# Layer-1 attention regrouped by four heads, on a new timetable

**Trace summary.** One profiled execution on the slowest core, in us unless ns is written; L12 is line 12 of the kernel. 1 busy time (PEld: TensorE's weight loads), 2 busy tenths in 40 slices (PEclk: granted clock), 3 DMA queues, 4 the chain that ended last, 5 costly groups with the idle time before them and its releaser, 6 DMA issues.

```text
span 414.1 us, 6353 instructions
## 1 busy us (share of the span) xinstructions
PE 340.2 (82%) x2337; PEld 237.8 (57%) x2337; DVE 282.0 (68%) x777; ACT 196.0 (47%) x352; POOL 22.3 (5%) x42
## 2 busy tenths in 40 slices
PE   5678788677999999669963999996927789997896
PEld 5556525556566457455532655675624547985786
DVE  3767543676667355944999678679799777555655
ACT  3558734386865334544511339996214265224100
POOL 7000000000000000008200000002000000000000
PEclk9969969898999999858986899999976599998999
DMA  8720000000233110003110210000000000000001
GB/s 244 160 56 2 2 0 2 0 2 2 76 132 116 40 50 0 1 2 147 59 51 2 101 52 1 0 2 0 2 0 0 2 0 2 0 2 25 27 0 52
DMA packets 15733, 14.64 MB, mean 35 GB/s; under 512 B 4756, under 2 KB 13400, under 8 KB 15704
## 3 DMA queue, kind: packets, MB, share of 16 engines
q1 hardware_dynamic: 14840, 13.20, 10.2%
q10 hardware_dynamic: 864, 1.05, 0.8%
HBM read 13.13 MB, written 1.11 MB: 34 GB/s over the span
## 4 chain that ended last, share of the span: by engine, by line
PE 50%; DVE 25%; ACT 15%; issue 6%; DMA 3%; SPq 0%; DVEq 0%; ACTq 0%
PE psum L568 9%; PE psum L386 8%; PE psum L745 7%; PE psum L578 4%; DVE seli L1349 3%; DVE sel L1346 3%; DVE qnT L1352 2%; PE psum L490 2%; DVE feat L1199 2%; DVE feat L1201 2%; PE psum L670 2%; PE psum L493 2%; ACT srow L959 2%; PE psum L645 2%; PE psum L656 2%
## 5 line engine op out<-in xcount | busy, mean ns | idle before, releaser
L568 PE MATMUL psum<-hT,gup 128*128 128x512 f32 x128 | 64.4, 627 | 0.0
L578 PEld LDWEIGHTS psum<-downg,act_sb 128*128 128x128 f32 x256 | 34.6, 200 | 27.5 <-DVE act_sb L1312 17.0
L917 ACT ACTIVATE t_sb<-psum,gub 128x512 f32<-128x512 f32 x32 | 22.0, 687 | 54.6 <-PE psum L568 33.1
L578 PE MATMUL psum<-downg,act_sb 128*128 128x128 f32 x256 | 35.8, 286 | 11.9 <-DVE act_sb L1312 11.9
L568 PEld LDWEIGHTS psum<-hT,gup 128*128 128x128 f32 x128 | 23.5, 203 | 20.1 <-issue 20.0
L745 PE MATMUL psum<-ewg,hm 128*128 128x128 f32 x256 | 33.4, 285 | 0.8 <-DVE hm L1449 0.7
L745 PEld LDWEIGHTS psum<-ewg,hm 128*128 128x128 f32 x256 | 31.4, 196 | 4.2 <-issue 2.2
L386 PE MATMUL psum<-ident,xn 128*128 128x128 f32 x64 | 13.4, 363 | 21.0 <-issue 10.4
L1449 DVE SCALAR_TENSOR_TENSOR hm<-psum,hT 128x512 f32<-128x512 f32 x32 | 21.7, 688 | 12.7 <-PE psum L745 11.0
L844 ACT ACTIVATE featT<-psum 128x512 f32<-128x512 f32 (+1 forms) x48 | 23.7, 526 | 12.9 <-PE psum L386 12.5
L386 PE MATMUL psum<-ident,feat 128*128 128x128 f32 x160 | 27.3, 310 | 1.8 <-ACT featT L844 1.8
(11 more groups left out here) (195 smaller groups left out, 626.6 us busy)
## 6 DMA issues: line engine op xcount, KB each, us to landing
wb<-w_rows SPq DMA_DIRECT2D x16, 512.0 KB, 3.8
x_sb<-in_L_attn_x_dram SPq DMA_DIRECT2D x4, 256.0 KB, 6.2
gup<-_L_ffn_gate_up_proj_dram SPq DMA_DIRECT2D x1, 1024.0 KB, 6.4
out_dram<-x_sb SPq DMA_DIRECT2D x4, 256.0 KB, 2.3
featT<-in_L_wmod_dram ACTq DMA_DIRECT2D x2, 384.0 KB, 3.5
downg<-in_L_ffn_down_proj_dram SPq DMA_DIRECT2D x1, 512.0 KB
ewg<-in_L_ffn_expert_W_dram SPq DMA_DIRECT2D x1, 512.0 KB
wqkv<-in_L_attn_w_kv_dram ACTq DMA_DIRECT2D x1, 128.0 KB, 5.0
```

The costliest lines, as they stand in the source:

```text
L568: filled(mm(ps, gup[:, e, c:c + I], hT[:, bcols(b, k)], start=True, stop=True), key)
L578: last = mm(sums[k][:, t * P:(t + 1) * P], act_sb[:, i % 2, t * P:(t + 1) * P], downg[:, b, e, :], start=False, stop=(e == E - 1), skip_gr ...
L917: freed(fn(t_sb[:, i % 2, :], ready(act, key), ACT.Gelu_apprx_sigmoid, bias=gub[:, 0, e:e + 1]), key)
```

**Old kernel.**

| what | value |
|---|---|
| time, median of 3 runs | 415.94 us (415.69 to 416.31) |
| the profiled execution: time / span | 416.14 us / 414.1 us |
| TensorE busy in products / in weight loads | 340.2 us (82%) / 237.8 us (57%) |
| VectorE, ScalarE, GpSimd busy | 282.0 us (68%), 196.0 us (47%), 22.3 us (5%) |
| mean granted TensorE clock | 0.909 |

**Reference program.**

```python
def _L1_attn_ref(x, Wq, bq, Wk, bk, Wv, bv, Wo, bo):
    ...
    B, T, D = x.shape
    H = N_HEADS
    ...
    q_norm = jnp.sum(jnp.abs(q), axis=-1)
    u = min(int(FACTOR * math.log(T)), T)
    _, index = jax.lax.top_k(q_norm, u)
    scores = jnp.einsum('bhqd,bhkd->bhqk', q, k) * scale
    causal = jnp.tril(jnp.ones((T, T), dtype=bool))
    scores = jnp.where(causal, scores, -jnp.inf)
    sel_scores = jnp.take_along_axis(scores, index[..., None], axis=2)
    sel_attn = jax.nn.softmax(sel_scores, axis=-1)
    sel_out = jnp.einsum('bhut,bhtd->bhud', sel_attn, v)
    attn_output = jnp.zeros_like(q)
    ...
    attn_output = attn_output.at[bI, hI, index].set(sel_out)
    out = attn_output.transpose(0, 2, 1, 3).reshape(B, T, D)
    return out @ Wo + bo
```

**Change tried.** The 544 picked rows (16 heads of 34) are laid out as four chunks of four heads with 32 queries each, and one small chunk of 32 rows with the two last queries of each head. Scores of a chunk contract over the 32 channels of its heads (a row group); values of the four chunks go to four column groups of one bank, transposed; one transposition brings them back, and the way back is again by column groups, in float32. Only the small chunk is split in two parts. Exponentials come in the order small, 0, 1, 2, 3. The timetable has marks inside each stage and offsets per engine, the other engines' steps wait for earlier stages, and the broadcast weights have two slots in place of three. In the functions from `scores` on, the diff shows the new lines and leaves the removed ones out.

```diff
-WSLOTS = 3
+WSLOTS = 2
...
-SLOTS = 8
-CHUNKS = -(-SEL // SLOTS)
-ROWS = CHUNKS * P
+OWN = 4
+SLOTS = P // OWN
+CHUNKS = H1 // OWN
+EXTRA = SEL - SLOTS
+RX = H1 * EXTRA
+ROWS = CHUNKS * P + RX
+PICKS = -(-SEL // 8)
+WIDE = P + OWN * EXTRA
+TURN = {CHUNKS: 0, 0: 1, 1: 2, 2: 3, 3: 4}
+ROW = {CHUNKS: 2, 0: 0, 1: 1, 2: 2, 3: 0}
...
+TIMES = {("A", 0): (9.87, 20.56, 31.26, 41.95, 52.65), ("B", 0): (50.02, 56.7, 63.38),
+         ("C", 0): (71.73, 79.46, 87.84), ("D", 0): (86.52, 100.91, 115.29, 128.51, 142.9),
+         ("A", 1): (52.74, 66.79, 80.84, 94.89, 108.94), ("B", 1): (121.53, 128.19, 139.88),
+         ("C", 1): (151.59, 155.8, 160.0), ("D", 1): (148.6, 166.19, 182.94, 199.82, 217.41),
...
+BEHIND = {("ACT", "A", 0): -0.2, ("DVE", "A", 0): 2.11, ("ACT", "B", 0): -0.78, ("DVE", "B", 0): 0.0, ("ACT", "C", 0): 0.0,
...
     def clock(self, key, at):
-        start, end = TIMES[key]
-        return start + at * (end - start) + sum(delay for place, delay in self.late[key] if place <= at)
-
-    def follow(self, stages):
-        agenda = [[self.clock(key, 0.0), n, stages[key[0]](key[1]), key]
+        marks = TIMES[key]
+        place = at * (len(marks) - 1)
+        n = min(int(place), len(marks) - 2)
+        return marks[n] + (place - n) * (marks[n + 1] - marks[n]) + sum(delay for start, delay in self.late[key] if start <= at)
+
+    def follow(self, engine, stages):
+        agenda = [[self.clock(key, 0.0) + BEHIND.get((engine, *key), 0.0), n, stages[key[0]](key[1]), key]
                   for n, key in enumerate(TIMES) if key[0] in stages]
+        waiting = {key: list(before) for key, before in BEFORE.items()}
         while agenda:
             entry = min(agenda, key=lambda a: a[:2])
+            open_stages = [e for e in agenda if e[3] in waiting.get(entry[3], ())]
+            if open_stages:
+                entry[0] = min(e[0] for e in open_stages) + 0.01
+                continue
+            waiting.pop(entry[3], None)
             at = next(entry[2], None)
             if at is None:
                 agenda.remove(entry)
             else:
-                entry[0] = self.clock(entry[3], at)
+                entry[0] = self.clock(entry[3], at) + BEHIND.get((engine, *entry[3]), 0.0)
...
-                    oh = onehot[:, t, :].bitcast(F32).rearrange("p (c w) -> p c w", c=CHUNKS)
-                    for j in range(NQ):
-                        last = mm(ps[Q * j:Q * (j + 1), 0:CHUNKS * Q], qv[:, b, t, Q * j:Q * (j + 1)],
-                                  oh[:, :, Q * j:Q * (j + 1)], start=(t == 0), stop=(t == TB - 1))
+                    oh = onehot[:, t, :].bitcast(F32)
+                    for n, w, at in ((P, P, 0), (OWN * EXTRA, OWN * EXTRA, CHUNKS * P)):
+                        for j in range(NQ):
+                            last = mm(ps[Q * j:Q * (j + 1), at and P:(at and P) + n], qv[:, b, t, Q * j:Q * (j + 1)],
+                                      oh[:, at + w * j:at + w * (j + 1)], start=(t == 0 and at == 0),
+                                      stop=(t == TB - 1), skip_group_check=True)
                 filled(last, ("gather", b))
...
                 yield 0.25, "MM", ()
                 moved(pe, ("gather", b))
                 for k in range(NBLK):
                     moved(pe, ("kT", b, k))
 
+                def scores(cs, k, until):
+                    for c in cs:
+                        ps = take("M", ("score", b, c, k), until)
+                        keys = slice(k * BLK, (k + 1) * BLK)
+                        if c == CHUNKS:
+                            ins = mm(ps[0:RX, :], qselx, kT[:, b, keys], start=True, stop=True)
+                        else:
+                            r = slice(Q * c, Q * (c + 1))
+                            ins = mm(ps, qsel[r, :], kT[r, b, keys], start=True, stop=True)
+                        filled(ins, ("score", b, c, k))
+
+                def turn_probs(c, until):
+                    pe.wait_ge(row_exp, b * (CHUNKS + 1) + TURN[c] + 1)
+                    rows = srow[:, ROW[c], :]
+                    if c == CHUNKS:
+                        ps = take("T", ("probx", b), until)
+                        for t in range(TB):
+                            last = nc.tensor.transpose(ps[:, t * RX:(t + 1) * RX], rows[0:RX, t * P:(t + 1) * P],
+                                                       ident[0:RX, 0:RX])
+                        filled(last, ("probx", b))
+                        return
                     for k in range(NBLK):
+                        transposes([rows[:, (k * TPB + t) * P:(k * TPB + t + 1) * P] for t in range(TPB)],
+                                   ("probT", b, c, k), until)
+
+                scores((CHUNKS,), 0, 0.29)
+                scores((CHUNKS,), 1, 0.3)
+                yield 0.3, "MM", ()
+                scores((0, 1), 0, 0.35)
+                yield 0.34, "T", ()
+                turn_probs(CHUNKS, 0.36)
+                yield 0.36, "MM", ()
+                scores((0, 1), 1, 0.41)
+                yield 0.39, "U", ()
+                moved(pe, ("probx", b))
+                ps = take("U", ("ox", b), 0.45)
+                for t in range(TB):
+                    last = mm(ps[0:RX, 0:D], probx[:, t, :], qv[:, b, t, D:2 * D], start=(t == 0), stop=(t == TB - 1))
+                filled(last, ("ox", b))
+                yield 0.45, "TT", ()
+                turn_probs(0, 0.5)
+                yield 0.48, "MM", ()
+                scores((2, 3), 0, 0.53)
+                yield 0.53, "TT", ()
+                turn_probs(1, 0.57)
+                yield 0.56, "MM", ()
+                scores((2, 3), 1, 0.62)
+                yield 0.65, "TT", ()
+                turn_probs(2, 0.7)
+                yield 0.72, "TT", ()
+                turn_probs(3, 0.76)
+                yield 0.77, "U", ()
+                ps = take("U", ("om", b), 0.8)
+                for c in range(CHUNKS):
                     for k in range(NBLK):
+                        moved(pe, ("probT", b, c, k))
+                for t in range(TB):
+                    for c in range(CHUNKS):
+                        last = mm(ps[Q * c:Q * (c + 1), 0:P], qv[:, b, t, D + Q * c:D + Q * (c + 1)], probT[:, c, t, :],
+                                  start=(t == 0), stop=(t == TB - 1), skip_group_check=True)
+                filled(last, ("om", b))
+                yield 0.81, "U", ()
+                moved(pe, ("om", b))
+                ps = take("U", ("o1", b), 0.85)
+                filled(nc.tensor.transpose(ps[:, 0:P], om, ident[:, :]), ("o1", b))
+
+                yield 0.86, "MM", [("logit", 1, b - 1)] if b else ()
+                moved(pe, ("ox", b))
+                moved(pe, ("o1", b))
+                pe.wait_ge(scat_ready, (b + 1) * (CHUNKS + 1))
                 for k in range(NBLK):
                     y = take("M", ("yT", b, k), 0.93)
+                    block = slice(k * BLK, (k + 1) * BLK)
+                    mm(y, oxhi, scat[0:RX, CHUNKS, block], start=True, stop=False, skip_group_check=True)
+                    mm(y, oxlo, scat[0:RX, CHUNKS, block], start=False, stop=False, skip_group_check=True)
                     for c in range(CHUNKS):
...
+
                 def penalty(c):
+                    if c == CHUNKS and b:
+                        ready(act, ("probT", b - 1, 2, NBLK - 1))
+                    if c == 0 and b:
+                        ready(act, ("probT", b - 1, 3, NBLK - 1))
+                    if c == 1 and b:
+                        ready(act, ("probT", b - 1, 1, NBLK - 1))
+                    if c == 2:
+                        ready(act, ("probx", b))
+                    if c == 3:
+                        ready(act, ("probT", b, 0, NBLK - 1))
+                    r = rows_of(c)
+                    fn(srow[r, ROW[c], :], iota_key[r, :], ACT.Relu, bias=farcol[r, b, c:c + 1], scale=FAR)\
                         .then_inc(row_pen, 1)
 
                 def soft(c):
+                    act.wait_ge(row_max, b * (CHUNKS + 1) + TURN[c] + 1)
+                    r = rows_of(c)
+                    fn(srow[r, ROW[c], :], srow[r, ROW[c], :], ACT.Exp, bias=rowst[r, 2, c:c + 1], scale=SCALE1,
+                       accum_out=rowst[r, 3, c:c + 1]).then_inc(row_exp, 1)
 
                 def turned(c):
+                    if b:
+                        ready(act, ("om", b - 1))
                     for k in range(NBLK):
                         ps = ready(act, ("probT", b, c, k))
+                        freed(fn(probT[:, c, k * TPB:(k + 1) * TPB, :].rearrange("p t w -> p (t w)"), ps,
                                  ACT.Copy), ("probT", b, c, k))
 
                 yield 0.23
                 act.wait_ge(far_ready, b + 1)
+                penalty(CHUNKS)
+                yield 0.26
                 penalty(0)
                 yield 0.28
                 penalty(1)
+                yield 0.3
+                soft(CHUNKS)
+                yield 0.36
+                ps = ready(act, ("probx", b))
```

(173 more changed lines are left out.)

82 lines of the change are left out of this document (14 added, 68 removed), and 16 rows, old and new, of tables (BEHIND, TIMES).

**Effect.** Change in run time: -4.7%.

The changed kernel takes 397.73 us (median of 4 runs, 396.06 to 402.32) against 416.12 us (415.69 to 416.64): ratio 0.9532, 95% interval 0.9504 to 0.956, so 18.4 us or 4.7% faster. The run of 402.32 us was disturbed and is not in the ratio.

A forecast was written before the change was run, and what follows sets the result against it. Layer-1 attention was taken as bound by different engines: ScalarE, closely followed by TensorE, in the first pass, TensorE in the second. 415.9 - 5.1 - 4.0 gave near 407 us, between 397 and 417; faster 0.79.

The forecast's parts named there:

- table loads: First pass, ScalarE: pairing chunk exponentials leaves three table round trips of five, 2 x 2.56 = 5.1 us less.
- the new order: Slower case: exponentials of chunk pairs stay apart, no table load saved; with other failures 417.5 us; slower overall 0.15.
- The saving of the second pass: Second layer-1 attention pass, TensorE: values save 3.1, scores 3.4, gather costs 2.5; net 4.0 us.
- the gather: Second pass, TensorE: instructions double from 64, which took 4.69 us, half only 8 columns wide; charged 2.5 us.
- the shorter way back: Given no saving of its own; left as reserve against the new order, with the shorter normalisation on VectorE.
- Values: Second pass, TensorE: 40 full products, 8.9 us, become 32 column-group products and eight full ones, 5.8 us; saves 3.1.
- the eight full products of the small chunk: Second pass, TensorE: the value products kept full, priced at 0.22 us each within the 5.8 us for values.
- Scores: Second pass, TensorE: ten products at 0.86 us, 8.6 us, take 5.2 if two row groups run at once; saves 3.4.

**Why the prediction had the direction and half of the size.**

I forecast 407 us, between 397 and 417: 5.1 us off for table loads in the first pass and 4.0 for TensorE in the second, with the new order as a risk that gains nothing. The kernel takes 397.7 us: faster as said, but with twice the gain, and inside the range by only 0.7 us, which is luck, as several terms were wrong in both directions.

Two steps failed. The saving of the second pass was mis-sized: it is 8.3 us (51.88 to 43.54) and not 4.0, above all because I charged the gather 2.5 us that it did not cost and put the shorter way back at nothing. And the gain of the order was put at nothing: with it the way from the first picks to the first selected queries is 5.6 us shorter, and the last layer's routing, with order and products together, 1.8 us. The table loads erred the other way, with 2.9 us measured for 5.1.

**The main cause of the 18.4 us is the pair of new products and new order; neither has any gain alone.** With the new products on the old timetable the kernel takes 417.15 us, with the old products on the new timetable 419.53, with both 397.73. The cheaper products show in the second pass under either timetable (51.88 us before, 43.38 and 43.54 after). But with the old timetable the profiled execution loses it elsewhere, against the changed kernel: 5.4 us up to the first selected queries, 7.0 from the second sample's normalisation to the second picks (45.57 against 38.56) and 6.3 in the last routing (23.40 against 17.11).

For the 7.0 us the runs show how. TensorE there idles 4.25 us ahead of the second sample's projections, and its granted clock over the stretch falls to 0.72 (0.81 in the changed kernel). In the kernel before it idled 2.00 us at this place, and the projections took 3.88 us:

```profile
285.21 1.31 PE L386 MATMUL psum<-ident,xn 128*128 128x128 f32 x8 [2.00 <-DVE xn L1171]
287.45 3.88 PE L609 MATMUL psum<-wqv,hT 128*128 128x256 f32 x16 [0.93 <-ACT hT L789]
```

In the changed kernel the first pass's values fill most of that gap. Filling the old order's gap with work that nothing reads, all else in the same order, gave a clock of 0.83 and 40.9 us for the stretch: 4.6 of the 7.0 us come back. That kernel took 414.41 us in all, and its interval (0.9928 to 1.0007 of the kernel before) overlaps that of the unfilled one (0.9974 to 1.0048): the stretch shows the effect, the total only points that way. Moving the values alone behind the first projections of the changed kernel gave a gap of 4.24 us, a clock of 0.73 and 402.40 us; about half of the 3.5 us lost in that stretch is the clock, the rest the values themselves, which then delay the projections (an estimate from the values' 1.95 us at full clock). The changed kernel still loses some clock there: its projections take 5.55 us at 0.69, and the stretch is no shorter than in the kernel before.

- **Values: mis-sized by a row at half clock.** I priced a column-group product at 0.126 us, from eight products of the layer-0 state sums in 1.01 us. That row is from a stretch with a granted clock of 0.51. In the timeline that group is followed by the next after 0.86 us (27.89 to 28.75); a later group of the same products, at a clock of 1.00, after 0.46 us (35.41 to 35.87) (timeline and windows of the kernel before):

```profile
27.89 1.08 PE L456 MATMUL psum<-feat,v 128*32 128x128 f32 x16
28.75 0.42 PE L461 MATMUL psum<-feat,v 128*32 128x32 f32 x16
...
35.41 0.65 PE L456 MATMUL psum<-feat,v 128*32 128x128 f32 x16
35.87 0.31 PE L461 MATMUL psum<-feat,v 128*32 128x32 f32 x16
```

```profile
22.00:29.00 7.00, 6.03 (x76) 4.53 (x76) 3.62 (x6) 2.68 (x8) 0.00 (x0) 0.51 0.14 41
34.67:36.20 1.53, 1.53 (x37) 0.94 (x36) 0.23 (x1) 0.68 (x3) 0.00 (x0) 1.00 0.05 11
```

  The 32 grouped products took 1.95 us, not 4.0. With the groups undone they took 7.38 us and the kernel 405.86. The Trainium skill, "TensorEngine Tiling (Array Packing)", section Theoretical Speedup, gives up to 4 times for a dimension of 32; the trace agrees, 7.38 / 1.95 = 3.8. In the second pass part of this was lost again: the eight full products of the small chunk, forecast at 1.8 us, ran there at a clock of 0.54 and took 3.40 (1.93 in the first pass). So the values save 5 us in the first pass, and in the second about 3.6, near the 3.1 that I forecast. Scores (L697), small chunk (L726) and values (L747) of the second pass after the change, with the clock of the second line:

```profile
323.32 2.04 PE L697 MATMUL psum<-kT,qsel 32*128 32x512 f32 x4
...
327.50 3.40 PE L726 MATMUL psum<-qv,probx 128*32 128x128 f32 x16
...
331.86 1.13 PE L697 MATMUL psum<-kT,qsel 32*128 32x512 f32 x4
...
343.01 1.95 PE L747 MATMUL psum<-probT,qv 128*32 128x128 f32 x64
```

```profile
327.50:330.83 3.33, 3.33 (x17) 2.62 (x16) 2.25 (x9) 2.20 (x4) 0.00 (x0) 0.54 0.00 0
```

- **Gather: charged for nothing.** I charged 2.5 us for twice the instructions. The 128 took 2.44 us in the first pass and 4.55 in the second, where the 64 had taken 4.69 on the path. In the second pass both gathers ended about 1 us after the last of VectorE's eight one-hot matrices (0.54 us each before, 0.50 after), so it seems to be these, and not the count of instructions, that set the pace.
- **Scores: over-estimated.** Forecast 3.4 us, from pairs of row groups in 0.86 us. Two pairs of the second pass took 1.06 us each, so the groups do run at once. But in the first pair the second product started 0.92 us late, right after VectorE had read its PSUM bank empty, and the pair took 2.04 us. All ten products took about 7.3 us in place of 8.6. With the row groups undone the runs, 397 to 404 us, decide nothing.
- **Way back: left at zero.** It fell from 4.55 us to 2 x (0.43 + 0.23 + 0.99) = 3.3 us per pass. In all, TensorE's busy time in the second pass fell by 6.9 us (47.08 to 40.15) and its idle time by 1.4.
- **Table loads: mechanism right, worth on the path over-estimated.** Four loads of 1.28 us fell away as forecast (20 to 16), but ScalarE then waits 1.49 us for VectorE and 1.90 us for TensorE. With the loads put back the kernel takes 400.58 us: they are worth 2.9 us, not 5.1.
- **Order: put down as a risk and priced at zero as a gain.** The way from first picks to first selected queries is 5.6 us shorter (19.87 to 14.26; 14.27 with the new marks alone, 19.65 with the old). The gather comes in one piece, and one expert step more now stands ahead of the picks: TensorE's expert products in this stretch fell by 4.1 us (14.7 to 10.6). And the risk was real: with one stage's marks made straight the changed kernel takes 416.22 us.

What stays open: in that last run the second pass also lost its gain (51.84 us), and the routing's 6.3 us in the old order stand behind an idle time of 4.49 us like the other gap; neither was tried by itself. New marks for two stages alone on the old timetable gave 418.94 us, so no small part of the timetable was found that does it. Two slots for the broadcast weights in place of three were not tried alone either; they went with the new products in every run.

**What to carry to other kernels.**

Before a duration is used as a price, read the granted clock of the stretch it comes from: the same instructions cost about twice as much at 0.5. When products get cheaper, look for the gap that they leave on TensorE and for what stands behind it; the order should put independent work there, or the gap takes back at a low clock what the products saved. Try the new arithmetic and the new order apart: here neither alone made the kernel faster.

**What the runs showed of the hardware that I had not expected.**

- After 4.25 us of idling TensorE ran projections and values at nearly half speed, at 1.2 in place of 2.4 GHz (values 3.64 against 1.95 us; granted clock 0.50 over the 8.5 us from the end of the gap), and four products that nothing reads, put into the gap, left the clock at 1.00 there and the values at 1.96 us.
- An exponential could follow a table load at once: the load at 253.76 us takes 1.28 us, and the exponential starts at 255.06. The Trainium skill, "ScalarE: Activation LUTs", section What ACT_TABLE_LOAD costs, counts a drain of some 1.38 us more to a switch; this trace shows none, and the measurement decides.
- The head of the program, the same code, varies by itself: the first picks came at 225.87 us in the changed kernel's profile and at 221.41 in the one with the values moved. Stretches counted from the picks compare the traces better than their ends.
